# A graph-attention stack: bias by matmul, a shorter score split, elu and plain norms on ScalarE, and new hand-made orders

## The chip, the cores and the metric

One Trainium2 chip, of which the kernel uses one core. The metric is the device time of a launch in microseconds, as the median of several runs. The core has TensorE (PE; its weight loads are PEld), VectorE (DVE), ScalarE (ACT), GpSimd (POOL) and SyncE (SP), which here only issues DMAs. Each works through a queue of its own in order, and they wait for one another by semaphores.

## What is computed

Eight graphs of 1024 nodes with 256 features pass four graph networks (L0 to L3); each result is added to its input and normalised. L1 has three layers, each attention and a hidden layer of 1024. `adj` is a 0/1 matrix with few ones.

```python
# attention, for a in 0..5: L0, the three layers of L1, L2, L3
e = leaky_relu(s_i[:, :, None] + s_j[:, None, :], 0.2)   # s, t: node features by a vector
p = softmax(where(adj, e, -big), axis=2)                 # L1: the diagonal is always allowed; L3: axis=1
agg = p @ moving
# L0, L2: x = layernorm(x + elu(agg)); L3: x = layernorm(x + leaky(agg))
# L1, per layer: h = layernorm(x + agg) * g1 + beta1
#                x = layernorm(h + gelu(h @ W1 + b1) @ W2 + b2) * g2 + beta2
# after L1: x = layernorm(x_before_L1 + x)
```

## The kernel before

**Tiles.** A pass is one attention or one hidden layer of one graph, 16 tiles. There are 9 passes for a graph and 72 in all, 1152 tiles. A tile of attention is a 128x512 block of scores: TensorE writes the mask (`ident_big` by `maskT`, L1270), in L1's layers the diagonal back (`ident_pos` by `maskD`, L1274), and a row term (`pick_r` by `rowr`, L1275) to one of two PSUM banks `vu`; VectorE takes the maximum of two column vectors and adds `vu` to give `xt` (L1751); ScalarE makes `p = exp(xt + t)` (L1455, L1459); TensorE contracts four 128-row chunks of `p` with the features, eight fp32 instructions, to `acc` (L1296, attention 5: L1319). `xt` and `p32` have four buffers each (`RING`). A tile of a hidden layer has six fp16 matmuls (L1336), two gelu (L1464, L1467), a difference on VectorE (L1742) and twelve matmuls (L1350, L1362).

**Halves.** Each pass has two halves of eight tiles (512 nodes). After a half the accumulators `acc` must be read before the next half's first contraction: `take` (L1649) on VectorE, for attention 0 and 4 into `e1` with a division by the row's sum (L1669). For these two, elu follows: `clip` (L1715), exp on ScalarE (L1436), `add_elu` (L1673). Then `norm_stats` (L1615), `rstd` by a power on GpSimd (L1479) and `norm_apply` (L1626): without affine part after attention 0, 4, 5 and the outer sum (L1634), with it elsewhere (L1639, L1644). GpSimd also adds the second bias b2 to `x_cur` ahead of the hidden layer's sum (L1483).

**Scores.** `score_columns` (L1534) makes s and t, `split_scores` (L1544) splits them into three bf16 parts, `rows` and `spread` turn them into rows (L1209, L1217), `maximum` (L1561) finds the largest neighbour of each node, and `make_row_term` (L1596) makes the row term from it. For nodes without neighbours a flag in row 0 of `rowr` adds the mean of the features by two matmuls (L1303, L1304).

**Order.** The graphs go in pairs. In a pair there are twelve slots (0, 1: attention 0 of graph 0 and of graph 1; 2 to 7: attention and hidden layer of L1, layer by layer; 8, 9: attention 4; 10, 11: attention 5). For each slot `PLAN` gives every side step a place among the slot's tiles on each engine that has part in it: `("take", 0, ("att", 0, 1), "D14.625")` runs on VectorE after tile 14 of the slot; `BEGIN` gives the place at which TensorE starts each tile's scores. `timetable` (L774) makes four queues of it, and `run` (L1041) works through them; an engine's instructions are issued in just this order. In the first pair the weights W1, W2 are split to two fp16 parts (L1400, L1695).

**Start.** A first block loads the constants and W0, W3, folds the attention vectors into the weights (L975) and ends before anything else begins; then SP loads x and adj of graph 0 and 1.

Of the kernel before, what the change touches and what calls it, by code (L numbers as in the profile page):

```python
# [5 lines left out]
ALU = mybir.AluOpType  # L6
# [8 lines left out]
P = 128  # L15
WSCALE = 64.0
# [4 lines left out]
SLOPE = 0.2  # L21
# [3 lines left out]
LAYERS = 3  # L25

# [10 lines left out]
    "diag_made": ("D", {"diag": 1}),  # L37
# [6 lines left out]
    "spr_made": ("D", {"row_term": 1}), "rr_ps": ("P", {"rr": 2}), "rr_made": ("A", {"rr": 2}),  # L44
    "acc_free": ("D", {"take": 4}), "elu_min": ("D", {"clip": 1}), "r3_made": ("D", {"scale": 1}),
    "elu_exp": ("A", {"elu": 1}), "hb_made": ("G", {"b2": 1}),
    "l3_copy": ("A", {"l3": 4}), "var_made": ("D", {"stats": 1}), "rstd_made": ("G", {"norm": 1}), "ln_made": ("D", {"norm": 1}),
# [10 lines left out]
        ("mask", 0, (0,), "D-1.96"),  # L58
        ("proj", 0, (0, 0), "A-1.931 P-1.941"),
        ("mask", 0, (1,), "D-1.92"),  # L60
        ("proj", 0, (0, 1), "A-1.897 P-1.912"),
        ("proj", 0, (0, 2), "A-1.862 P-1.882"),
        ("split", 0, (0, 0), "D-1.88"),
        ("proj", 0, (0, 3), "A-1.828 P-1.853"),
        ("mask", 0, (2,), "D-1.84"),
        ("tr", 0, (0, 1), "A-1.793 P-1.824"),
        ("mask", 0, (3,), "D-1.8"),
        ("proj", 0, (0, 4), "A-1.759 P-1.794"),
        ("proj", 0, (0, 5), "A-1.724 P-1.765"),
        ("split", 0, (0, 1), "D-1.76"),  # L70
        ("proj", 0, (0, 6), "A-1.69 P-1.735"),
        ("max", 0, (0, 0, (2, 3)), "D-1.72"),
        ("proj", 0, (0, 7), "A-1.655 P-1.706"),
        ("mask", 0, (4,), "D-1.68"),
        ("rows", 0, (0, 0), "A-1.621 P-1.676"),
        ("t", 0, (0, 0), "A-1.586 P-1.647"),
        ("max", 0, (0, 0, (0, 1)), "D-1.64"),
        ("s8", 0, (0, 0), "A-1.552 P-1.618"),
        ("mask", 0, (5,), "D-1.6"),
        ("mean", 0, (0,), "D-1.52 A-1.517 P-1.588"),  # L80
        ("max", 0, (0, 0, (4, 5)), "D-1.56"),
        ("rows", 0, (0, 1), "A-1.483 P-1.559"),
        ("t", 0, (0, 1), "A-1.448 P-1.529"),
        ("s8", 0, (0, 1), "A-1.414 P-1.5"),
        ("max", 0, (0, 1, (2, 3)), "D-1.48"),
        ("maskT", 0, (0,), "A-1.379 P-1.471"),
        ("maskT", 0, (1,), "A-1.345 P-1.441"),
        ("mask", 0, (6,), "D-1.44"),
        ("maskT", 0, (2,), "A-1.31 P-1.412"),
        ("max", 0, (0, 1, (4, 5)), "D-1.4"),  # L90
        ("maskT", 0, (3,), "A-1.276 P-1.382"),
        ("max", 0, (0, 1, (0, 1)), "D-1.36"),
        ("maskT", 0, (4,), "A-1.241 P-1.353"),
        ("tr", 1, (0, 1), "A-1.207 P-1.324"),
        ("mask", 0, (7,), "D-1.32"),
        ("maskT", 0, (5,), "A-1.172 P-1.294"),
        ("max", 0, (0, 0, (6, 7)), "D-1.28"),
        ("maskT", 0, (6,), "A-1.138 P-1.265"),
        ("max", 0, (0, 1, (6, 7)), "D-1.24"),
# [13 lines left out]
        ("mask", 1, (7,), "D4.5"),  # L113
        ("tr", 1, (0, 0), "A7.5 P6.75"),
        ("take", 0, ("att", 0, 0), "D7.5"),
        ("norm", 0, ("att0", 0), "D10.667 G8.06"),
        ("proj", 1, (0, 0), "A10.091 P8.111"),
        ("proj", 1, (0, 1), "A10.182 P8.222"),
        ("proj", 1, (0, 2), "A10.273 P8.333"),
        ("proj", 1, (0, 3), "A10.364 P8.444"),  # L120
        ("proj", 1, (0, 4), "A10.455 P8.556"),
        ("proj", 1, (0, 5), "A10.545 P8.667"),
# [672 lines left out]
def build(nc, x, adj, W0, a0, attn_w, attn_b, W1, b1, W2, b2, g1, beta1, g2, beta2, W_fc, W_attn, W3, a3, out):  # L795
# [10 lines left out]
    with ctx:  # L806
# [976 lines left out]
```

## Time and profile before

| | us |
|---|---|
| median of 3 runs (3494.31 to 3495.32) | 3495.29 |
| profiled execution | 3489.31 |
| its span, first to last instruction | 3487.5 |
| TensorE busy | 3216.2 |
| VectorE busy | 2935.4 |
| ScalarE busy | 1567.5 |
| GpSimd busy | 310.8 |

Ends of matmuls are modelled and matmuls overlap, so TensorE's busy time holds some time in which nothing is issued. The kernel reads 71.0 MB from HBM and writes 14.7 MB, 25 GB/s over the span: DMA is of little weight but for the start. Sizes of the loads at the start: x of a graph 1024 KB, W0 and W3 256 KB each, a block of adj 512 KB, an attention vector pair 256 KB, 15 constants of 128 KB and 3 of 256 KB, and small ones. In the rows below DVE is VectorE, ACT is ScalarE and POOL is GpSimd; `[n <-X]` is idle time of the engine ahead of the row and what ended it.

### The profile page before, as it was taken

Reading aid. Unit: us, or ns where it says so; the run is one execution under the profiler, and the core shown is the slowest. Engines: PE = TensorE matmul, PEld = TensorE weight load, DVE = VectorE, ACT = ScalarE, POOL = GpSimd, SP = SyncE. Lnnn points to the kernel's source line nnn. Section 1 sums busy time; section 2 is a strip of 40 time slices with the busy share of each in tenths; the row PEclk is TensorE's granted clock in tenths of the full one; section 3 lists DMA queues with packets and bytes.
Section 4 is the critical chain, followed back from the end, with each engine's and each line's share of the span. In section 5 each row is a group of like instructions: output and inputs, shape, how many; then the busy total and the mean of one; then the engine's idle time right before and its main releaser. Section 6 shows DMA issues by size and latency. Waiting matters only on the chain. (4 is left out here: it accounts for less than half of the span.)

```text
span 3487.5 us, 51213 instructions
## 1 busy us (share of the span) xinstructions
PE 3216.2 (92%) x17725; PEld 2296.0 (66%) x17908; DVE 2935.4 (84%) x8645; ACT 1567.5 (45%) x2727; POOL 310.8 (9%) x214
## 2 busy tenths in 40 slices
PE   5899899999999999999998999999999899999997
PEld 3666666666666666666676766666666666666665
DVE  4798888898789888899778988889877998888886
ACT  3434444434544444443454444444445344444443
POOL 0011110100001111110000111111000011111000
PEclk9999999999999999999999999999999999999999
DMA  5100101011100000002010000000200000000000
GB/s 165 45 16 1 49 1 49 1 67 43 37 13 1 1 25 1 37 19 91 13 37 1 1 25 1 37 1 31 79 25 25 1 1 25 1 25 1 1 1 25
DMA packets 43904, 88.92 MB, mean 25 GB/s; under 512 B 5984, under 2 KB 27904, under 8 KB 43648
## 3 DMA queue, kind: packets, MB, share of 16 engines
q1 hardware_dynamic: 43648, 85.65, 7.3%
q8 instruction: 143, 2.34, 0.3%
q14 instruction: 113, 0.93, 0.1%
HBM read 70.96 MB, written 14.68 MB: 25 GB/s over the span
## 5 line engine op out<-in xcount | busy, mean ns | idle before, releaser
L1296 PE MATMUL acc<-feat,p 128*128 128x258 f32 x4096 | 972.5, 388 | 36.3 <-ACT p L1455 32.2
L1296 PEld LDWEIGHTS acc<-feat,p 128*128 128x128 f32 x4096 | 777.0, 192 | 190.5 <-ACT p L1455 48.7
L1455 ACT ACTIVATE p<-xt,st 128x512 f32<-128x512 f32 x640 | 448.3, 720 | 657.3 <-DVE xt L1751 635.1
L1751 DVE SCALAR_TENSOR_TENSOR xt<-s_row,n8t,vu 128x512 f32<-128x512 f32 x768 | 552.6, 745 | 124.5 <-PE vu L1275 71.8
L1336 PE MATMUL vu<-yT,w1h 128*128 128x512 f16 x1536 | 459.5, 381 | 24.6 <-ACT ph L1467 9.1
L1464 ACT ACTIVATE p<-vu,b1c 128x512 f32<-128x512 f32 x384 | 264.0, 688 | 417.5 <-PE vu L1336 410.8
L1573 DVE CUSTOM_DVE_ANT_0 junk<-t_row,mask 128x512 bf16<-128x512 f32 x640 | 440.9, 739 | 3.3 <-ACT t_row L1419 2.1
L1479 POOL TENSOR_TENSOR rstd<-vare,neg_half 128x4 f32<-128x4 f32 x160 | 191.4, 1196 | 2826.5 <-DVE vare L1624 2826.5
L1350 PE MATMUL acc<-w2h,ph 128*128 128x256 f16 x1536 | 357.3, 273 | 1.8 <-DVE x_cur L1665 0.7
L1350 PE MATMUL acc<-w2l,ph 128*128 128x256 f16 x1536 | 357.0, 273 | 0.0
L1270 PE MATMUL vu<-maskT,ident_big 128*128 128x512 fp8e4 x768 | 298.8, 389 | 53.3 <-DVE xt L1751 43.3
L1742 DVE TENSOR_TENSOR pl<-p,ph 128x512 f16<-128x512 f32 x384 | 263.8, 707 | 73.6 <-ACT ph L1467 64.1
L1336 PE MATMUL vu<-yT,w1l 128*128 128x512 f16 x768 | 292.2, 380 | 0.0
L1319 PE MATMUL acc<-feat,p 128*128 128x256 f32 x1024 | 255.6, 400 | 16.8 <-DVE feat L1687 16.3
L1467 ACT ACTIVATE ph<-vu,b1c 128x512 f16<-128x512 f32 x384 | 261.4, 681 | 0.0
L1296 PE MATMUL acc<-x_in,p 128*128 128x258 f32 x1024 | 243.8, 389 | 3.6 <-ACT p L1455 2.2
L1336 PEld LDWEIGHTS vu<-yT,w1h 128*128 128x128 f16 x1536 | 148.3, 98 | 147.8 <-ACT ph L1467 13.6
L1319 PEld LDWEIGHTS acc<-feat,p 128*128 128x128 f32 x1024 | 200.3, 200 | 57.4 <-DVE feat L1687 23.7
L1275 PE MATMUL vu<-rowr,pick_r 128*128 128x512 bf16 x585 | 227.9, 390 | 0.0
L1296 PEld LDWEIGHTS acc<-x_in,p 128*128 128x128 f32 x1024 | 194.9, 193 | 42.3 <-ACT p L1455 6.9
L1362 PE MATMUL acc<-w2h,pl 128*128 128x256 f16 x1536 | 222.6, 273 | 0.0
L1350 PEld LDWEIGHTS acc<-w2h,ph 128*128 128x128 f16 x1536 | 150.2, 98 | 54.8 <-DVE x_cur L1665 3.8
(150 smaller groups left out, 4130.4 us busy)
## 6 DMA issues: line engine op xcount, KB each, us to landing
adj_sb<-in_adj_dram SPq DMA_DIRECT2D x64, 512.0 KB, 4.1
x_in<-in_x_dram SPq DMA_DIRECT2D x8, 1024.0 KB, 6.4
out_dram<-x_cur SPq DMA_DIRECT2D x16, 512.0 KB, 3.0
adj_sb<-in_L_gnn_W_dram SPq DMA_DIRECT2D x6, 1024.0 KB, 6.9
w1h<-w_split SPq DMA_DIRECT2D x9, 512.0 KB, 3.2
w1l<-w_split SPq DMA_DIRECT2D x9, 512.0 KB, 4.2
w2h<-w_split SPq DMA_DIRECT2D x9, 512.0 KB, 6.1
w2l<-w_split SPq DMA_DIRECT2D x9, 512.0 KB, 7.1
```

Source lines behind the costliest of these rows:

```text
L1270: pe.matmul(vu[:, T % 2, :], ident_big[:, :], maskT[g][:, j * N + half * HALF:j * N + (half + 1) * HALF], start=True, stop=False)
L1275: pe.matmul(vu[:, T % 2, :], pick_r[:, :], rowr[g][:, half * HALF:(half + 1) * HALF], start=False, stop=True).then_inc(v_ps, 1)
L1296: last = pe.matmul(acc[:, c, 0:R], p32[:, s, c * P:(c + 1) * P], moving(g, a)[:, j, :], start=(j == 0), stop=(j == NC - 1 and a not in (0, ...
L1319: last = pe.matmul(dst, p32[:, s, c * P:(c + 1) * P], feat[g][:, j, 0:D], start=(j == 0 and ic % 2 == 0), stop=(j == NC - 1), skip_group_c ...
L1336: last = pe.matmul(vu[:, T % 2, :], wt[:, fc, k * P:(k + 1) * P], y[:, fc, half * HALF:(half + 1) * HALF], start=(fc == 0 and i == 0), sto ...
L1350: pe.matmul(acc[:, c, 0:D], ph[:, s, c * P:(c + 1) * P], wt[:, k, :], start=(k == 0 and i == 0), stop=False)
L1455: act.activation(p32[:, s, :], xt[:, A % RING, :], ACT.Exp, bias=t_j).then_inc(p_made, 1)
L1464: act.activation(p32[:, s, :], vu[:, T % 2, :], ACT.Gelu, bias=bias, scale=1.0 / WSCALE).then_inc(p_made, 1)
L1467: act.activation(ph[:, T % FFN_RING, :], vu[:, T % 2, :], ACT.Gelu, bias=bias, scale=1.0 / WSCALE).then_inc(p_made, 1)
L1573: lag(dve.tensor_tensor_reduce(junk[:, c % 2, :], t_row[:, half * HALF:(half + 1) * HALF], m[:, col:col + HALF], 1.0, -3e38, ALU.subtract, ...
L1742: dve.tensor_tensor(pl[:, T % FFN_RING, :], p32[:, T % RING, :], ph[:, T % FFN_RING, :], ALU.subtract).then_inc(pl_made, 1)
L1751: dve.scalar_tensor_tensor(out=xt[:, A % RING, :], in0=s8_row[g][:, half * HALF:(half + 1) * HALF], scalar=n8t[g][:, j:j + 1], in1=vu[:, T ...
```

## The change

- **Second bias.** GpSimd's addition is gone. `b2_rows` holds 64 x b2 in three bf16 parts on partitions 0, 32 and 64; a matmul of ones by it opens each accumulator of a hidden layer. `split_bias` makes the parts, ahead of the first weight of each layer in the first pair.
- **Split.** s and t are split as they are; the factor 0.8 of s moves to ScalarE's copy of the row (`s8`).
- **Row term.** One flag instead of `keep`, fewer operations; attention 5's column maxima have a step of their own (`colmax`), for which only exp waits.
- **Mean.** High and low part of the mean lie in rows 0 and 32 of one tile, with the flag in both: one matmul for two.
- **Diagonal.** It is taken out of `maskT` for L1's layers (`diag`) and put back for attention 4 (`undiag`), on VectorE; the matmul with `ident_pos` is gone.
- **elu.** `grab`: VectorE inverts the sums, ScalarE copies the accumulators with that scale and takes exp; the minimum with 1 is in `add_elu`; `take` and `clip` are gone for attention 0 and 4.
- **Plain norms.** `plain`: VectorE makes -mean x rstd, ScalarE applies scale and bias. `rstd` is doubled, one for each graph of a pair.
- **Start.** The first block loads only W0, W3, the vectors, x of graph 0 and two blocks of adj. The other constants (22 loads) go after x of graph 1 and ahead of adj of graph 1, with a semaphore of their own.
- **Orders.** All of `PLAN` and `BEGIN` is new (the weights' places are not).

```diff
-        ("take", 0, ("att", 0, 0), "D7.5"),
-        ("norm", 0, ("att0", 0), "D10.667 G8.06"),
+        ("grab", 0, ("att", 0, 0), "D7.5 A7.5"),
+        ("plain", 0, ("att0", 0), "D11.5 A11.429 G9.06"),
-        ("mask", 0, (7,), "D-1.32"),
+        ("mask", 0, (7,), "D-1.417"),
...
+                    def load_constants():
+                        for l in range(L):
+                            for k, a in enumerate((g1, beta1, b2, g2, beta2)):
+                                sp_.dma_start(lnc[:, l, k, :], a[l].partition_broadcast(P)).then_inc(const_loaded, 16)
...
-                    load_x(0)
-                    load_adj(0)
+                    load_adj(0, 2)
                     load_x(1)
+                    load_constants()
                     load_adj(1)
...
-                        if a in (1, 2, 3) and j // HC == half:
-                            k = j % HC
-                            pe.matmul(vu[:, T % 2, k * P:(k + 1) * P], ident_pos[:, :], maskD[g][:, j, :], start=False, stop=False)
...
-                                pe.matmul(acc[:, c, 0:R], e_row, mnh[g][:, :], start=False, stop=False)
-                                last = pe.matmul(acc[:, c, 0:R], e_row, mnl[g][:, :], start=False, stop=True)
+                                last = pe.matmul(acc[:, c, 0:R], e_row, mn[g][:, :], start=False, stop=True)
...
                             if k == 0:
                                 wait_accumulator(T, half, c)
+                                pe.matmul(acc[:, c, 0:D], ones_b[:, :], b2_rows[:, l, :], start=True, stop=False)
...
+                        if name == "grab":
+                            half = rest[2]
+                            act.wait_ge(rinv_made, at(rinv_made, "grab", g, *rest))
+                            if e1_read:
+                                act.wait_ge(ln_plain, e1_read[-1])
+                            for c in range(HC):
+                                k = half * HC + c
+                                act.activation(e1[:, c, :], acc[:, c, 0:D], ACT.Copy, scale=rinv[:, k:k + 1]).then_inc(acc_read, 1)
+                            act.wait_ge(acc_read, at(acc_read, "grab", g, *rest))
+                            act.activation(e2[:, :, :], e1[:, :, :], ACT.Exp).then_inc(elu_exp, 1)
+                        if name == "plain":
+                            act.wait_ge(nmr_made, at(nmr_made, "plain", g, *rest))
...
+                            for c in range(HC):
+                                k = half * HC + c
+                                last = act.activation(dst[:, c, :], src[:, c, :], ACT.Identity, bias=nmr[G][:, k:k + 1],
+                                                      scale=rstd[G][:, k:k + 1])
+                            last.then_inc(ln_plain, 1)
...
-                        if name == "b2":
-                            l = rest[0]
-                            pool.wait_ge(tr_ps, at(tr_ps, "tr", g, f"ffn{l}", half))
-                            pool.tensor_tensor(nodes(x_cur[g], half), nodes(x_cur[g], half),
-                                               lnc[:, l, 2:3, :].broadcast_to([P, HC, D]), ALU.add).then_inc(hb_made, 1)
...
                         dve.wait_ge(maskT_made, at(maskT_made, "maskT", g, NC - 1))
+                        dve.wait_ge(v_ps, TILES * (pass_index(g, "att", 0) + 1))
...
+                        for part, cs in diag_parts(u8(maskT[g])):
+                            last = dve.tensor_tensor(part, part, maskD[g][:, cs, :].bitcast(U8), ALU.subtract)
                         last.then_inc(diag_made, 1)
+
+                    def put_diagonal(g):
+                        dve.wait_ge(v_ps, TILES * (pass_index(g, "att", 3) + 1))
...
-                        dve.tensor_scalar(c2[:, 0, cs], st[G][:, 0, cs], 1 - SLOPE, None, ALU.mult)
                         dve.tensor_scalar(n8t[G][:, cs], st[G][:, 1, cs], SLOPE - 1, None, ALU.mult)
-                        link(dve.tensor_copy(c2[:, 1, cs], st[G][:, 1, cs]))
...
+                    def norm_shift(g, name, half):
+                        cs = slice(half * HC, (half + 1) * HC)
+                        dve.wait_ge(rstd_made, at(rstd_made, "plain", g, name, half))
+                        dve.scalar_tensor_tensor(out=nmr[g][:, cs], in0=mv[:, cs, 0], scalar=-1.0, in1=rstd[g][:, cs],
+                                                 op0=ALU.mult, op1=ALU.mult).then_inc(nmr_made, 1)
...
+                    def invert_sums(g, kind, i, half):
+                        dve.wait_ge(tile_done, TILES * pass_index(g, kind, i) + 8 * (half + 1))
+                        dve.reciprocal(rinv[:, half * HC:(half + 1) * HC], acc[:, :, D]).then_inc(rinv_made, 1)
```

## Rows read from the trace of the kernel before

**Rows 1.** The page, part 1: busy time, share of the span, instructions
```profile
PE 3216.2 (92%) x17725; PEld 2296.0 (66%) x17908; DVE 2935.4 (84%) x8645; ACT 1567.5 (45%) x2727; POOL 310.8 (9%) x214
```

**Rows 2.** Table by stage: length, busy (count) by engine, granted clock, DMA share, GB/s
```profile
0.00:20.00 20.00, 0.00 (x0) 0.00 (x0) 3.49 (x30) 0.00 (x0) 0.70 (x6) 1.00 0.74 172
134.70:198.00 63.30, 48.16 (x201) 32.93 (x202) 49.88 (x146) 20.12 (x29) 2.39 (x2) 0.86 0.20 67
1014.30:1064.80 50.50, 43.13 (x201) 30.33 (x202) 47.03 (x147) 16.30 (x27) 2.39 (x2) 0.93 0.00 1
...
1321.70:1405.40 83.70, 81.92 (x488) 58.00 (x491) 73.67 (x214) 40.08 (x62) 9.56 (x6) 1.00 0.00 1
1490.90:1583.20 92.30, 85.77 (x503) 59.46 (x507) 88.01 (x258) 41.78 (x65) 12.44 (x8) 1.00 0.10 29
1583.20:1633.50 50.30, 46.04 (x216) 32.22 (x218) 46.03 (x145) 15.27 (x26) 3.61 (x3) 0.97 0.23 82
1633.50:1692.60 59.10, 54.21 (x261) 40.21 (x265) 51.26 (x141) 28.92 (x63) 2.02 (x2) 0.97 0.14 48
1692.60:1740.00 47.40, 44.17 (x199) 34.16 (x203) 32.47 (x107) 19.75 (x49) 1.01 (x1) 0.93 0.07 23
```

**Rows 3.** The waits: who waited for whom, total, times, longest
```profile
ACT p L1455 <- DVE xt L1751: 635.1, 296, 6.8
```

**Rows 4.** Timeline in slot 1: start, length, engine, line, operation, tiles, shapes, count
```profile
1020.87 5.38 PE L1296 MATMUL acc<-feat,p 128*128 128x258 f32 x24
...
1021.94 1.27 DVE L1524 TENSOR_TENSOR maskD<-maskT,ident_u 128x896 uint8<-128x896 uint8 x2
1023.14 1.37 DVE L1634 TENSOR_SCALAR x_in<-e,mv,rstd 128x256 f32<-128x256 f32 x4
...
1028.55 0.72 ACT L1455 ACTIVATE p<-xt,st 128x512 f32<-128x512 f32 x1 [5.72 <-DVE xt L1751]
...
1033.12 0.27 PE L1303 MATMUL acc<-mnh,rowr 128*128 128x258 f16 x1
...
1033.23 0.27 PE L1304 MATMUL acc<-mnl,rowr 128*128 128x258 f16 x1
...
1034.42 1.66 DVE L1669 TENSOR_SCALAR e<-acc,rinv 128x256 f32<-128x256 f32 x4
```

**Rows 5.** Groups by line: count, busy, mean ns of one, idle before
```profile
L1573 DVE CUSTOM_DVE_ANT_0 junk<-t_row,mask 128x512 bf16<-128x512 f32 x640 | 440.9, 739 | 3.3 <-ACT t_row L1419 2.1
...
L1483 POOL TENSOR_TENSOR x_cur<-x_cur,ln_const 128x1024 f32<-128x1024 f32 x48 | 118.7, 2472 | 344.5 <-PE misc L1172 344.5
L1459 ACT ACTIVATE p<-xt,cbias,keep 128x512 f32<-128x512 f32 x128 | 103.3, 809 | 118.9 <-DVE xt L1751 118.9
...
L1587 DVE SCALAR_TENSOR_TENSOR cmax<-st,cmax 128x8 f32<-128x8 f32 x24 | 12.2, 506 | 0.8
...
L1411 ACT ACTIVATE feat<-misc 128x256 f32<-128x256 f32 x64 | 24.2, 379 | 0.0
...
L1715 DVE TENSOR_SCALAR e<-e 128x1024 f32<-128x1024 f32 x32 | 22.1, 690 | 0.7
...
L1552 DVE TENSOR_SCALAR c<-st 128x4 f32<-128x4 f32 x96 | 16.2, 168 | 36.4 <-ACT feat L1411 23.9 <-ACT x_in L1411 10.4
```

**Rows 6.** Two lines' instructions: duration min/median/max, first and last start
```profile
L1573 DVE CUSTOM_DVE_ANT_0 junk<-t_row,mask x640: 673/685/2842, 52.4 to 3320.1; 128x512 bf16<-128x512 f32 x160
...
L1751 DVE SCALAR_TENSOR_TENSOR xt<-s_row,n8t,vu x768: 725/746/750, 73.5 to 3464.4; 128x512 f32<-128x512 f32 x192
```

**Rows 7.** Timeline of the start
```profile
28.45 0.68 DVE L982 COPY score_v<-acc 128x512 f32<-128x512 f32 x1
...
29.40 0.37 SPq L1080 DMA_DIRECT2D x_in<-in_x_dram  x1
...
35.41 1.97 PE L1172 MATMUL misc<-ident_f,x_in 128*128 128x128 f32 x8 [12.03 <-DMA x_in<-in_x_dram]
...
76.64 3.72 PE L1296 MATMUL acc<-feat,p 128*128 128x258 f32 x16 [0.30 <-ACT p L1455]
```

More of the change, by code:

```diff
@@ L66 @@
[L66 to L87, printed above, removed]
@@ L188 @@
-        ("row_term", 0, (1,), "D14.6"),
-        ("cols", 1, (1, (2, 3)), "D14.8"),
-        ("take", 1, ("att", 0, 1), "D14.9"),
+        ("plain", 0, ("att0", 1), "D1.667 A1.5 G0.06"),
+        ("elu", 0, (0, 1), "D0.333"),
+        ("stats", 0, ("att0", 1), "D0.667"),
+        ("s8", 1, (0, 1), "A3.5 P1.75"),
+        ("cols", 0, (1, (4, 5)), "D3.5"),
+        ("cols", 0, (1, (6, 7)), "D5.25"),
+        ("split", 0, (1, 1), "D5.5"),
+        ("split", 0, (1, 0), "D5.75"),
+        ("rows", 0, (1, 0), "A9.25 P6.4"),
@@ new lines @@
+        ("split", 0, (1, 0), "D5.75"),
+        ("rows", 0, (1, 0), "A9.25 P6.4"),
+        ("rows", 0, (1, 1), "A9.5 P6.8"),
+        ("grab", 1, ("att", 0, 0), "D7.5 A7.5"),
+        ("s8", 0, (1, 0), "A9.75 P8.5"),
+        ("elu", 1, (0, 0), "D9.5"),
+        ("plain", 1, ("att0", 0), "D12.2 A12.25 G10.06"),
+        ("t", 0, (1, 0), "A11.5 P10.667"),
+        ("stats", 1, ("att0", 0), "D11.5"),
+        ("max", 0, (1, 0, (6, 7)), "D12.4"),
+        ("t", 0, (1, 1), "A12.5 P12.5"),
+        ("max", 0, (1, 0, (0, 1)), "D12.6"),
@@ L282 @@
     "slot_2": [
-        ("clip", 1, (0, 1), "D-0.5"),
-        ("elu", 1, (0, 1), "D1.667 A-0.5"),
-        ("cols", 1, (1, (0, 1)), "D1.333"),
-        ("norm", 1, ("att0", 1), "D6.2 G2.06"),
+        ("cols", 1, (1, (2, 3)), "D0.5"),
+        ("plain", 1, ("att0", 1), "D3.333 A3.5 G1.06"),
+        ("elu", 1, (0, 1), "D2.25"),
         ("stats", 1, ("att0", 1), "D2.5"),
-        ("split", 1, (1, 0), "D4.5"),
-        ("rows", 1, (1, 0), "A6.333 P6.375"),
-        ("cols", 1, (1, (4, 5)), "D6.4"),
@@ L668 @@
-        ("scale", 0, (6,), "D12.75"),
-        ("scale", 0, (7,), "D14.5"),
-        ("maskT", 2, (0,), "A18.5 P14.75"),
+        ("grab", 1, ("att", 4, 1), "D0.5 A0.5"),
+        ("plain", 1, ("att4", 1), "D6.333 A6.333 G2.06"),
+        ("scale", 0, (0,), "D2.25"),
+        ("elu", 1, (4, 1), "D2.5"),
+        ("rows", 1, (5, 0), "A4.5 P2.75"),
+        ("scale", 0, (1,), "D2.75"),
+        ("s8", 1, (5, 0), "A6.667 P3.5"),
+        ("split", 1, (5, 0), "D4.25"),
+        ("stats", 1, ("att4", 1), "D4.5"),
```

1340 lines of the change are left out of this document (684 added, 656 removed), and 28 rows, old and new, of the table BEGIN.

## The prediction

> **What bounds the kernel now.** I read the shares of the page first [rows 1], then a table by stage of the second pair of graphs (one "slot" is the passes of one graph in one round; twelve slots are a pair) [rows 2], then the waits [rows 3], then single stretches. TensorE is busy 3216.2 of 3487.5 us, VectorE 2935.4, ScalarE 1567.5. So TensorE leads on average, but the average hides three kinds of slot. In the slots with a hidden layer (1321.7 to 1405.4 is one) TensorE is busy 81.9 of 83.7 us: nothing but fewer matmuls would help. In slot 1 (1014.3 to 1064.8) VectorE is busy 47.0 of 50.5 us and TensorE only 43.1; slots 7, 8 and 9 (from 1490.9, 1583.2, 1633.5) are near that: VectorE 88.0 of 92.3, 46.0 of 50.3, 51.3 of 59.1. In slots 0, 10 and 11 both have room (slot 10, from 1692.6: 32.5 and 44.2 of 47.4) and what is lost goes to hand-overs. The waits say the same: VectorE's score tile xt is what ScalarE's exp waits for, 635.1 us in 296 waits [rows 3]. A stretch of slot 1 shows how [rows 4]: after 1026.1 TensorE has nothing to contract, since VectorE does norms (1.37 us for four operations) and score columns between two score tiles and ScalarE's exp sat idle 5.72 us for its xt. Idle time also drops the granted clock, 0.93 in that slot and 0.86 in the first pair's slot 1 (134.7 to 198.0), between the levels 2.4 and 1.2 GHz [rows 2]; full clock costs 5.38 us for 24 fp32 matmuls, 0.217 each [rows 4].
>
> The profiled execution took 3489.3 us with a span of 3487.5; the median of the runs is 3495.3. I sum against the span and add 7.8 us for what lies between it and the median.
>
> **VectorE loses work.** Instruction counts and durations from [rows 4, 5]. (a) elu's take: 32 halves of four scaled copies, 1.66 us a half, 53 us; and clip, 32 x 0.69 = 22. (b) norms without affine part: 64 halves x 1.37 = 88. They leave a small shift on VectorE, priced by the smallest operation there (L1552, 168 ns): 64 x 0.17 = 11 back. (c) the split loses two operations of 0.17 in 96 splits: 32; the row term loses about 0.4 in 40: 16. (d) The second bias on GpSimd goes, 48 x 2.47. Its VectorE cost shows in lines apart from it: the maximum (L1573) has a median of 685 ns, a mean of 739 over 640 and a maximum of 2842 [rows 5, 6]; a tiny operation (L1587) has a mean of 506 over 24, against 168 for L1552, which is as small. The excess is 54 ns x 640 = 35 us and 0.34 x 24 = 8 us, 43 together, from these two lines alone. L1751, which reads one operand from PSUM, never goes beyond 750 ns [rows 6]: so it is a lock on SBUF operands, not a slow engine. The Trainium skill ("SBUF — State Buffer", the rules on the shared port pair) says that this pair is locked for a whole instruction and that two SBUF inputs on VectorE contend with a GpSimd instruction that reads SBUF. By that rule each of the 48 would hold up one such instruction by about 1.9 us, 91 us in place of 43, and the sum would be some 8 us lower. (e) Added: the diagonal is taken out of maskT and put back, two more uint8 pairs of the kind that costs 1.27 us [rows 4], 8 x 2 x 1.27 = 20. Removed 53 + 22 + 88 + 32 + 16 + 43 = 254, added 31: **VectorE 223 us lighter**, 56 a pair, about 38 of them in slots 0, 1 and 8 to 11.
>
> **TensorE.** Removed: 128 mean matmuls (L1303 and L1304 start 0.11 apart [rows 4], so 14 us) and 192 matmuls against the diagonal (128 columns; half of that interval, 0.055: 11). Added: 192 for the bias, 256 columns, of 16-bit operands like those, 0.11: 21. Net -4 us, all of it on the path.
>
> **ScalarE gains work.** 128 scaled copies from PSUM and 256 shifts, each 128x256. The nearest rows: a plain copy of that size 379 ns, and 809 against 720 ns for a second per-partition operand at 512 columns [rows 4, 5]. I take 379 + 90 = 0.47 for a grab and 0.56 for a shift; bounds are 0.38 and 0.72 (the 512-column exp). With 0.07 overlap that is 51 + 125 = 176 us, ScalarE at 50%. A half's shift is then 2.0 us in ScalarE's queue, a grab 1.7 plus elu's exp, which is there before too, and the exps of the tiles queue behind them. Cover: exp is idle 2.1 us before 296 of its tiles (635.1 / 296) [rows 3], which is just the length of a block. Where the cover is missing TensorE waits up to 2 us. At the hand-over of a half nothing is lost: before, xt of the tile after next waited behind VectorE's 1.66 us take; now its exp waits behind ScalarE's 1.7 and elu's exp. I charge +10 us, between 0 (all covered) and 160 (96 blocks x 1.7). The skill's page "ScalarE: Activation LUTs" speaks against the move: in its rules for kernel authors it gives mul and add to VectorE, and it prices a pointer operand at about 93 ns. By its figures a shift is 585 ns and four take 2.06 us against VectorE's 1.37 here; no number of the sum changes by it, since the place of the time counts, not its length.
>
> **New waits.** grab makes both VectorE (reciprocal) and ScalarE wait on the last matmul of a half; queued behind are one score tile and one exp, as in take. A plain norm has one more hop (GpSimd's power, VectorE's shift of 0.17, ScalarE) ahead of transposes and score columns: in slots 0 and 9 it is some 1 us later, and the new order has other steps there. diag and undiag wait on v_ps of a whole pass, when it is over anyway. colmax frees attention 5's row term from the maxima.
>
> **The slots.** Slot 1: VectorE has 47.0; away go two norms (2.7), two takes (3.7), a clip, two pairs of columns (3.0, to slots 0 and 2), 1.1 of small operations; 1.6 comes: 37.4, below TensorE's 43.1, so 50.5 becomes 44: -6.5. Slot 7 gets three masks and undiag, and loses norms and two locks: -3. Slot 8 (two masks, columns, take, clip, two norms away; 46 to 37): 50.3 to about TensorE's 46.0, -4. Slot 9 (three takes, clips, norms; 51 to 40): -4. Slots 0, 10 and 11, latency bound: -1.5 each. Slots 2 to 6 are as full as the one of 83.7 us, in which TensorE is idle 1.8 [rows 2]; the lock and lighter norms give -6 together. -28 a pair, clock included, -112 for four.
>
> **Start.** The setup waits for all 26 constant loads: VectorE ends it at 29.1, x of graph 0 is issued at 29.4 and transposed at 35.4; the first contraction runs at 76.6 [rows 7]. Now x and two blocks of adj go with the weights: at the 172 GB/s of the first 20 us [rows 2] the 2.0 MB of x, weights and vectors take 12 us, and with VectorE's own 6 us after them the setup ends near 20; the transposes follow at once, 15 us earlier. 22 constant loads (2.7 MB, 16 us at that rate) are moved ahead of graph 1's adj in SP's queue, and VectorE's queue holds graph 1's first masks ahead of the first score tiles: that may take 7 back. Taken: -15, bounds -20 and -5. split_bias (nine linked operations, 3 us) runs three times where VectorE waits for ScalarE's half of the weights anyway: +1.
>
> **Sum.** 3487.5 - 112 - 4 + 10 - 15 + 1 = 3367.5, and 7.8: **3375 us**, -3.4%.
>
> **Rivals.** *Little of it is on the path* (chance 0.15): hidden-layer slots are full, and the others keep waiting on round trips (rows to t, rr to the first score tile), so a third of -112 comes: 3375 + 75 = 3450, 3425 to 3485. For: slot 10, where VectorE leaves 15 us idle and TensorE still 3. Against: slot 1. *More* (0.11): without idle time the clock stays up. Slots 1 and 8 to 10 lose (1 - granted clock) x length = 10 us a pair [rows 2], 40 in all, of which the forecast takes back a quarter; with all of it and the start at its bound 3375 - 30 - 5 = 3340, and down to 3290 if slots 0 to 11 come to TensorE's busy time. *ScalarE becomes late* (0.09): blocks of 1.7 to 2 us fall where the ring of four tiles is empty; 96 x 1.7 = 163 against the gain: 3375 + 153 = 3528. It decides from the point where exp's idle time before a tile is under 2 us, so slots 0, 9 and 11 with ScalarE at half load come first. Within 0.2% of before (7 us, about what a measurement of this kernel can tell from no change), where a late step of the new order eats the gain: 0.03. The forecast itself, 3340 to 3425, has 0.62.
>
> Faster by over 0.2%: 0.62 + 0.15 + 0.11 = 0.88; same 0.03; slower 0.09. The range leaves out the slower case, the upper half of the first rival and half of the second: 3315 to 3460.
>
> **What would show it.** VectorE's busy time 2935 to about 2710, with maxima of L1573's kind under 750 ns everywhere; ScalarE about 1745; slot 1 near 44 us, slot 8 near 46; hidden-layer slots within 2 us of before; the first contraction near 62 us. Wrong if exp's waits turn from xt to ScalarE's own queue, if the gaps ahead of the first score tile grow, or if hidden-layer slots fall much: then the lock cost more than I say.

## The result and the profile after the change

The changed kernel takes 3460.13 us (median of 4, 3459.41 to 3460.36) against 3494.8 for the kernel before (3492.31 to 3495.32): ratio 0.9902, 95% interval 0.9885 to 0.9919. That is 35 us less, where 120 were forecast. It lies just outside the stated range of 3315 to 3460, at its slow end, and it is the place of the rival "little of it is on the path" (3450, 3425 to 3485). The profiled execution has a span of 3457.5 us, 30.0 below the one before.

First the page's busy times, which answer to [rows 1]:

```profile
PE 3224.4 (93%) x17780; PEld 2302.2 (67%) x17780; DVE 2714.8 (79%) x8079; ACT 1735.3 (50%) x3111; POOL 189.0 (5%) x166
```

VectorE lost 220.6 us of busy time (forecast 223), ScalarE gained 167.8 (forecast 176). The loads came out as said; the time did not follow them. The table by stage shows where (columns as in [rows 2]: stretch, length, busy time of PE, weight load, DVE, ACT, POOL, granted clock, DMA share, GB/s). The stretches are slots 0, 1, 5, 7, 8, 9 and 10 of the second pair.

```profile
938.20:1005.10 66.90, 59.65 (x317) 42.70 (x314) 46.02 (x132) 39.21 (x82) 3.93 (x3) 0.92 0.05 16
1005.10:1054.10 49.00, 43.01 (x195) 29.70 (x193) 37.58 (x121) 24.07 (x44) 2.01 (x2) 0.97 0.00 1
...
1306.60:1389.70 83.10, 82.23 (x494) 58.81 (x494) 69.78 (x209) 40.14 (x62) 4.81 (x4) 1.00 0.00 1
1474.30:1569.70 95.40, 88.67 (x510) 60.28 (x510) 82.95 (x245) 43.48 (x70) 6.91 (x6) 0.98 0.11 34
1569.70:1619.60 49.90, 45.78 (x217) 31.76 (x216) 43.92 (x129) 25.82 (x46) 3.39 (x3) 1.00 0.24 86
1619.60:1671.50 51.90, 50.23 (x248) 38.31 (x246) 37.19 (x106) 29.77 (x70) 2.38 (x2) 1.00 0.12 40
1671.50:1718.00 46.50, 43.98 (x206) 33.06 (x207) 32.74 (x107) 25.08 (x60) 1.01 (x1) 0.96 0.07 23
```

Slot 1 is the row to dwell on. VectorE is busy 37.58 us there, where the forecast had worked out 37.4, and TensorE 43.01 of 49.0. Yet the slot is only 1.5 us shorter than before: VectorE's idle time went from 3.5 to 11.4 us, TensorE's only from 7.4 to 6.0. Cut in two, the slot shows why. First the kernel before, cut where TensorE's long waits begin; then the changed kernel, cut where its t row arrives (see below), without the slot's last 3.4 us:

```profile
1014.30:1051.00 36.70, 34.80 (x161) 24.91 (x161) 33.88 (x99) 13.39 (x22) 1.01 (x1) 1.00 0.00 1
1051.00:1064.80 13.80, 8.34 (x40) 5.42 (x41) 13.16 (x49) 2.91 (x6) 1.38 (x1) 0.74 0.00 1
...
1005.10:1034.40 29.30, 29.30 (x138) 21.36 (x137) 18.95 (x60) 14.29 (x26) 2.01 (x2) 1.00 0.01 1
1034.40:1050.70 16.30, 11.60 (x51) 7.92 (x52) 15.74 (x51) 6.41 (x12) 0.00 (x0) 0.90 0.00 0
```

In the changed kernel TensorE never stands still in the first 29.3 us, and VectorE has 10 us of room there that nobody needs. In the next 16.3 us VectorE is full (15.74), with sixteen maxima and the row term in it, and TensorE is busy for 11.60 only. The load was taken off the slot's sum, not off the stretch that TensorE waits in. Summed over the four pairs, in us:

| slots | forecast | measured |
|---|---|---|
| start, to the first contraction | -15 | -10.3 |
| 0 | -6 | +19.5 |
| 1 | -26 | -9.6 |
| 2 to 6 | -24 | -11.9 |
| 7 | -12 | +10.1 |
| 8 | -16 | -0.6 |
| 9 | -16 | -28.9 |
| 10 and 11 | -12 | +1.7 |

The slots give 19.7 us and the start 10.3, together the 30.0 of the spans. Slots 7 to 9 have to be read together: three masks and a split went from slot 8 to 7; a mask, a projection and a block of scaled copies from 9 to 8; and five steps from 9 to 10, which lengthens 7 and shortens 9.

The waits, two lines of them (engine, line, what it waited for: us in total, times, longest):

```profile
ACT p L1477 <- DVE xt L1812: 558.2, 297, 8.0
...
DVE xt L1812 <- PE vu L1274: 191.5, 147, 8.5
```

exp still waits for xt, 558 us against 635 [rows 3], and no less often (297 times against 296). But VectorE in its turn now waits for TensorE's base tile for 191.5 us, which was 71.8 us in 57 waits before. Where VectorE got lighter, it mostly waits longer.

Where a slot ends, two stretches of the timeline show what holds TensorE (start, length, engine, line, operation, count, in brackets the idle time before it and who ended it). The end of slot 1:

```profile
1038.70 0.75 DVE L1812 SCALAR_TENSOR_TENSOR xt<-s_row,n8t,vu 128x512 f32<-128x512 f32 x1
...
1039.36 0.69 DVE L1618 CUSTOM_DVE_ANT_0 junk<-t_row,mask 128x512 bf16<-128x512 f32 x1
...
1043.64 0.69 DVE L1618 CUSTOM_DVE_ANT_0 junk<-t_row,mask 128x512 bf16<-128x512 f32 x1
...
1044.26 0.75 DVE L1812 SCALAR_TENSOR_TENSOR xt<-s_row,n8t,vu 128x512 f32<-128x512 f32 x1
...
1045.10 0.72 ACT L1477 ACTIVATE p<-xt,st 128x512 f32<-128x512 f32 x1 [4.16 <-DVE xt L1812]
...
1045.87 2.60 PE L1295 MATMUL acc<-feat,p 128*128 128x258 f32 x8 [2.87 <-ACT p L1477]
```

Eight maxima, 0.61 apart, stand between the last two score tiles; the last tile's exp waits 4.16 us and TensorE 2.87. None of the sixteen can stand ahead of the t row, which ScalarE copies only at 1034.4, 16 us after the split that it is made from; until then VectorE was idle for 10 us. The end of slot 0:

```profile
994.28 0.19 DVE L1625 TENSOR_TENSOR spr<-resr,spr 128x8 bf16<-128x8 f32 x1
...
994.53 1.04 PE L1226 MATMUL misc<-ident_b,spr 128*33 128x128 bf16 x8 [2.75 <-DVE spr L1625]
...
994.58 1.57 ACT L1441 ACTIVATE e<-acc,rinv 128x256 f32<-128x256 f32 x4 [2.10 <-DVE rinv L1731]
...
996.18 1.06 ACT L1443 ACTIVATE e<-e 128x1024 f32<-128x1024 f32 x1
...
997.15 1.05 ACT L1433 ACTIVATE rowr<-misc 33x512 bf16<-33x512 f32 x2
...
998.35 0.58 PE L1217 MATMUL misc<-rows,pick_s 6*128 6x512 bf16 x1 [2.78 <-ACT rowr L1433]
...
1000.67 4.70 PE L1200 MATMUL misc<-feat,mean_w 128*33 128x258 f32 x16
```

TensorE waits 2.75 us for the row term, then 2.78 for its copy, which stands behind the new block of scaled copies and elu's exp in ScalarE's queue (1.57 and 1.06). The 16 mean matmuls behind it take 4.70 us, at a lower granted clock (last section).

### The profile page after: what moved, and what is told of

It reads as the page before. It is cut to its first block and busy times, and to the rows that moved or that the text cites. A ratio compares the mean times of both kernels' runs of the same rounds, so it can differ in the third digit from the quotient of the medians.

```text
span 3457.5 us, 50881 instructions
## 1 busy us (share of the span) xinstructions
PE 3224.4 (93%) x17780; PEld 2302.2 (67%) x17780; DVE 2714.8 (79%) x8079; ACT 1735.3 (50%) x3111; POOL 189.0 (5%) x166
## 5 line engine op out<-in xcount | busy, mean ns | idle before, releaser
L1812 DVE SCALAR_TENSOR_TENSOR xt<-s_row,n8t,vu 128x512 f32<-128x512 f32 x768 | 551.3, 745 | 225.8 <-PE vu L1274 191.5
L1618 DVE CUSTOM_DVE_ANT_0 junk<-t_row,mask 128x512 bf16<-128x512 f32 x640 | 404.6, 686 | 1.0
L1349 PE MATMUL acc<-w2l,ph 128*128 128x256 f16 x1536 | 364.0, 273 | 0.0
L1274 PE MATMUL vu<-rowr,pick_r 128*128 128x512 bf16 x768 | 295.0, 384 | 0.0
## 6 DMA issues: line engine op xcount, KB each, us to landing
x_in<-in_x_dram SPq DMA_DIRECT2D x8, 1024.0 KB, 5.6
adj_sb<-in_L_gnn_W_dram SPq DMA_DIRECT2D x6, 1024.0 KB, 6.8
```

The source lines that it names most:

```text
L1274: pe.matmul(vu[:, T % 2, :], pick_r[:, :], rowr[g][:, half * HALF:(half + 1) * HALF], start=False, stop=True).then_inc(v_ps, 1)
L1349: pe.matmul(acc[:, c, 0:D], ph[:, s, c * P:(c + 1) * P], wt[:, k, :], start=False, stop=False)
L1618: lag(dve.tensor_tensor_reduce(junk[:, c % 2, :], t_row[:, half * HALF:(half + 1) * HALF], m[:, col:col + HALF], 1.0, -3e38, ALU.subtract, ...
L1812: dve.scalar_tensor_tensor(out=xt[:, A % RING, :], in0=s8_row[g][:, half * HALF:(half + 1) * HALF], scalar=n8t[g][:, j:j + 1], in1=vu[:, T ...
```

## The experiments

Times are medians; the interval is that of the ratio to the kernel before, measured together with it. The kernel before had medians of 3489.8 to 3494.8 us in these comparisons, so differences of a few us between two runs are not certain; where the ratios say something else than the medians, both are given.

**1. The old order with the new operations.** The plan's steps and begins as in the kernel before, each new step where the old one stood (elu's exp comes right behind the scaled copies; the diagonal goes in slots 1, 2, 6 and 7):

```diff
-        ("plain", 0, ("att0", 0), "D11.5 A11.429 G9.06"),
-        ("proj", 1, (0, 0), "A10.5 P8.333"),
+        ("plain", 0, ("att0", 0), "D10.667 A10.667 G8.06"),
+        ("proj", 1, (0, 0), "A10.091 P8.111"),
...
```

> All operations of the changed kernel, in the order of the kernel before (take becomes grab, clip goes, a plain norm stays where the norm was; the diagonal is taken out four tiles into slot 1, of the other graph in slot 2, and put back in slots 6 and 7). Theory O (the operations save what I forecast, and the new order of slots 11, 0 and 1 gives some 55 us of it back, that of slots 7 and 8 some 25): slot 0 is 61 us or less against 66.9, slot 1 about 45 against 49.1, and the time is 3400 or below. Theory R (little of the removed work is on the path, whatever the order): 3445 to 3475. Theory S (the blocks of scaled copies and shifts on ScalarE stand in the path and the new order is what keeps them out of it): 3480 or more.

Measured 3547.31 us, ratio 1.0159 (1.0144 to 1.0175): 55 us slower than the kernel before. Theory O, which I held, falls; S is the one that named 3480 or more. In the third pair slot 1 is 56.3 us against 50.0 before, slot 2 88.8 against 84.6, slot 8 55.2 against 50.2. In that slot 1 (line 1435 is the shift, 1558 a score column, 1460 exp):

```profile
1902.45 2.07 ACT L1435 ACTIVATE x_in<-e,nmr,rstd 128x256 f32<-128x256 f32 x4 [1.82 <-DVE nmr L1664]
...
1904.66 0.42 DVE L1558 CUSTOM_DVE_ANT_0 junk<-x_in,score_v 128x256 bf16<-128x256 f32 x1 [2.24 <-issue]
...
1908.66 0.72 ACT L1460 ACTIVATE p<-xt,st 128x512 f32<-128x512 f32 x1 [4.13 <-DVE xt L1795]
```

The four shifts end at 1904.52, and VectorE, whose next step is the score columns of just these rows and waits for them in the code, stood still for 2.24 us until then (the row names only `issue`); the next xt is behind the columns, and exp waits 4.13 us. Before, norm and columns were neighbours in one queue and nothing waited.

**2. The old order in slots 11 and 0 to 3 alone** (the same edit there).

> The changed kernel with the order of the kernel before in slots 11 and 0 to 3 alone (diagonal taken out in slots 1 and 2). Theory O: slots 0 and 1 give back 8 to 12 us a pair, 3415 to 3430. Theory R: within 8 us of the changed kernel's 3460. Theory S: 3475 or more.

Measured 3489.26, ratio 0.9992 (0.9982 to 1.0001): 29 us slower than the changed kernel, in theory S's range. Slots 0 to 3 are those of run 1 (63.0, 56.4, 89.0, 85.7 in the fourth pair), slots 4 to 10 those of the changed kernel. In the third pair slot 0 is 3.9 us shorter in the old order, but slots 1 and 2 are 7.3 and 3.5 longer: theory O is refuted again.

**3. The diagonal taken out later.**

```diff
 in slot 0:
-        ("diag", 0, (), "D14.929"),
 in slot 1:
-        ("diag", 1, (), "D14.6"),
+        ("diag", 0, (), "D4.2"),
 in slot 2:
+        ("diag", 1, (), "D4.2"),
```

> The changed kernel, in which only the place of the diagonal's removal differs: four tiles into the next slot instead of ahead of that slot's first score tile. At the end of slot 0 of the changed kernel these four operations (2.6 us) run right ahead of the first score tile of slot 1. Theory O: part of the order's loss is this: 2 to 4 us a pair, 3445 to 3453. Theories R and S: under 2 us, since the mean's matmuls (4.7 us) follow on TensorE anyway.

Measured 3473.58, ratio 0.9947 (0.9932 to 0.9961): 13 us slower. No theory had that sign. At the new place the four operations stand between the score columns, and the split is done 15.3 us into slot 1 where the changed kernel has it at 13.0 (second pair); at the old one they stand where TensorE goes through the means anyway. Slot 1 is 50.6 against 49.1. That the later split is the whole cost was not tested apart.

**4 to 8 and 16. Which engine, in which order.** Norms back on VectorE (in the steps of both engines):

```diff
-                            last = act.activation(dst[:, c, :], src[:, c, :], ACT.Identity, bias=nmr[G][:, k:k + 1],
-                                                  scale=rstd[G][:, k:k + 1])
+                            last = dve.tensor_scalar(dst[:, c, :], src[:, c, :], mv[:, k, 0:1], rstd[g][:, k:k + 1],
+                                                     ALU.subtract, ALU.mult)
```

Scaled copies back on VectorE:

```diff
-                                act.activation(e1[:, c, :], acc[:, c, 0:D], ACT.Copy, scale=rinv[:, k:k + 1]).then_inc(acc_read, 1)
+                            dve.tensor_scalar(e1[:, c, :], acc[:, c, 0:D], rinv[:, k:k + 1], None, ALU.mult).then_inc(acc_read, 1)
```

> The changed kernel with the plain norms back on VectorE (four operations of 0.34 us in place of the shift of 0.17), its order as it is. My forecast puts 77 us of VectorE work back, some 30 of them into slots where VectorE was full: 3480 to 3490. Theory R: under 10 us slower, 3462 to 3470. Theory S (256 shifts of 0.59 us on ScalarE stand in the path): 5 to 20 us faster.

> The order of the kernel before again, with the scaled copies and the plain norms back on VectorE; of the change it keeps the bias by matmul, the shorter split and row term, no clip, the diagonal taken out and put back, the start. Theory H (the loss of the first run, 55 us over the kernel before, is hand-overs: VectorE's next step needs what ScalarE now makes, and its queue stands still for 2 us each time): the time falls below the kernel before, 3430 to 3465, about 30 to 60 us for the 113 us of VectorE work that are still gone, less 20 for the diagonal. Theory D (the loss is the diagonal's four operations and the late column term, not ScalarE): 3520 or more.

> The order of the kernel before, plain norms back on VectorE, scaled copies on ScalarE. Theory H with norms as the worse half (64 blocks of 2.1 us that the score columns wait for, against 32 of 1.6): 3480 to 3500. If the scaled copies are the worse half: 3520 or more. Theory D: 3540.

> The changed kernel in its own order with the scaled copies of elu's accumulator back on VectorE (32 halves of 1.4 us and more), norms on ScalarE. My forecast priced these at 42 us of VectorE, some 20 on the path: 3475 to 3485. If the new order hides them on either engine, as it does the norms (plus 6): 3462 to 3470.

> The changed kernel in its own order with scaled copies and plain norms both back on VectorE (119 us of its work). If each alone is hidden by slack that both would share, the two together cost more than the sum of the single ones: 3485 or more; if VectorE's load is nowhere the bound in this order: 3465 to 3475.

> The fourth cell: the order of the kernel before, scaled copies back on VectorE, plain norms on ScalarE. If the two kinds of block cost on their own there (copies 20, norms 50): 3525 to 3532. If a norm's block hurts only where a block of copies has already pushed ScalarE late: 3495 to 3510.

Measured, us (ratio and its interval in brackets; all have the rest of the change):

| | order of the kernel before | order of the change |
|---|---|---|
| both on VectorE | 3477.89 (0.9962, 0.9947 to 0.9977) | 3491.99 (1.0005, 0.9995 to 1.0014) |
| norms on VectorE, copies on ScalarE | 3497.58 (1.002, 1.0011 to 1.0029) | 3465.88 (0.9927, 0.9912 to 0.9941) |
| copies on VectorE, norms on ScalarE | 3535.52 (1.0128, 1.0111 to 1.0145) | 3472.67 (0.9948, 0.9931 to 0.9965) |
| both on ScalarE | 3547.31 (run 1) | 3460.13 (the change) |

What follows. (By the ratios some of these steps differ by up to 4 us.) In the old order the norms on ScalarE cost 50 to 58 us and the copies 12 to 20, by themselves as well as together: the norms' shifts are the worse block, since the score columns stand right behind them. In the new order both together bring 32; the norms have 6 of it when the copies are moved (9 by the ratios) and 19 when they are not. The new order without the moves is 14 us worse than the old one. So neither the moves nor the order is a gain by itself; they make one only together, and then the time is 18 us under the best cell without moves (3477.89 to 3460.13). Run 5 lies in neither range: theory H gave 3430 to 3465, 13 us too low, and D (3520 or more) is out. What it bears out of H is the cause of run 1's loss: 69 us of it come with the blocks on ScalarE. What it refutes is H's size for the gain without them. Run 4 lies in theory R's range, run 6 where the norms are the worse half, run 7 between its two ranges, run 16 at 3.5 us above the first of its. Run 8 is beyond the 3485 named for moves that share slack: one back costs 6 or 13 (9 or 16 by the ratios), both 32 (36).

The cell of run 5 matters most for the forecast. Its page says

```profile
PE 3238.7 (93%) x17780; PEld 2308.1 (66%) x17780; DVE 2843.3 (82%) x8399; ACT 1566.9 (45%) x2727; POOL 190.1 (5%) x166
```

VectorE is 92 us lighter than before, nothing was moved to ScalarE, and the time falls 12 us, of which the start has 8.8. Slots 2 and 6 are longer by 1.9 and 2.8 us a pair, which takes some of the gain back; the diagonal's steps stand there, but no run separates them. Slot 1 has VectorE at 44.96 us in place of 47.03 and takes 50.9 us in the second pair, against 50.4.

**9. The second bias by matmul alone**, on the kernel before:

```diff
+                                pe.matmul(acc[:, c, 0:D], ones_b[:, :], b2_rows[:, l, :], start=True, stop=False)
...
-                            pool.tensor_tensor(nodes(x_cur[g], half), nodes(x_cur[g], half),
-                                               lnc[:, l, 2:3, :].broadcast_to([P, HC, D]), ALU.add).then_inc(hb_made, 1)
```

> The kernel before with one part of the change alone: the second bias by matmul from the split rows, nothing on GpSimd but the power, its order unchanged. My forecast: VectorE 43 us lighter (2935 to about 2892), TensorE 21 us of matmuls more on the path, some 15 to 20 us back in the slots where VectorE was full or the hidden layer's column waited: within 5 us of 3490. If the lock had held up the path in the hidden slots too: 3470 or less. If only the matmuls are on the path: 3505 to 3512.

Measured 3487.09, ratio 0.9988 (0.9978 to 0.9997), as forecast. The page:

```profile
PE 3247.1 (93%) x18100; PEld 2322.1 (67%) x18100; DVE 2883.8 (83%) x8674; ACT 1567.1 (45%) x2727; POOL 189.8 (5%) x166
```

VectorE is 51.6 us lighter although it splits the bias (8 us); GpSimd's additions held it for about 60 us, not 43. The 4 us that this is worth are net of the 192 matmuls that the run adds to TensorE (21 us by the prediction's price), so they give no exchange rate.

**10 and 11. A better order for slots 0 and 1.** In slot 1 of the changed kernel:

```diff
-        ("rows", 0, (1, 0), "A9.25 P6.4"),
+        ("rows", 0, (1, 0), "A5.6 P4.6"),
-        ("t", 0, (1, 0), "A11.5 P10.667"),
+        ("t", 0, (1, 0), "A6.5 P5.7"),
-        ("max", 0, (1, 0, (6, 7)), "D12.4"),
+        ("max", 0, (1, 0, (6, 7)), "D7.6"),
...
```

> The changed kernel, slot 1 and the diagonal laid out anew: rows, t and s8 of the next attention follow the split at once (in the changed kernel rows are made 5.7 us after the split and t 16 us after it), the sixteen maxima are spread two by two between the score tiles from tile 8 on (there, 11 of them stand ahead of the last two score tiles, for which TensorE waits 1.6 and 2.9 us), the diagonal goes where VectorE stands idle. Theory C (the chain columns, split, rows, t, maxima, row term sets slots 0 and 1, not the load of any engine): slot 1 falls from 49.1 to 44 to 46, 3440 to 3450. Theory H (hand-overs to ScalarE's blocks set it): slot 1 within 1 us of 49.1, 3455 or more.

> As the run before, and slot 0 in the order of the kernel before, in which it took 63.0 with the same operations against 66.9 (its projections, split and maxima come two to three tiles earlier). Theory C: 3 to 4 us a pair more, 3425 to 3437. Theory H: the score columns and the norm at the head of slot 1 come late, slot 1 grows by as much, 3450 or more.

Measured 3457.82, ratio 0.9907 (0.9891 to 0.9924), and 3456.05, ratio 0.99 (0.9885 to 0.9915). Slot 1 is 47.5 in the first: 1.6 gained of the 3 to 5 that theory C asked for. The 2.87 us gap named above is gone, but TensorE now waits 0.82, 1.29 and 1.10 us for tiles of exp in the second half of the slot:

```profile
1026.00:1046.00 20.00, 16.67 (x72) 11.58 (x70) 19.31 (x56) 10.08 (x18) 1.01 (x1) 1.00 0.00 1
```

VectorE is full there (19.31 of 20 us): the maxima come earlier and stand between the score tiles. In run 11 slot 0 is 63.7 in the third and fourth pair (65.4 in the second), slot 1 48.4 and slot 2 up to 87.0, and the first contraction comes 3.9 us later: again much of what one place gives another takes. Theory C's times are missed in both runs and theory H's are met, though slot 1 fell by more than the 1 us that H allowed. Neither run can be told from the changed kernel (0.9907 and 0.99 against 0.9902), and no run with the full work beats it by more than the measurement.

**12 to 15. Load taken away, with nothing in its place.** Of a plain norm only one column of one of its four rows of nodes is left (runs 12 and 14), in runs 13 and 15 of elu's scaled copies one column each as well; waits and order stay. The kernels leave out the normalisation, so what they return is not the function. In the kernel before (12, 13) it is VectorE's load, in the changed kernel (14, 15) ScalarE's. Run 12:

```diff
-                            for c in range(HC):
+                            for c in range(HC - 1, HC):
                                 k = half * HC + c
-                                last = dve.tensor_scalar(dst[:, c, :], src[:, c, :], mv[:, k, 0:1], rstd[:, k:k + 1],
+                                last = dve.tensor_scalar(dst[:, c, 0:1], src[:, c, 0:1], mv[:, k, 0:1], rstd[:, k:k + 1],
```

> The kernel before with the plain norms' operations left out: one element a partition in place of four tiles of 256 columns, the waits and the order as they are, nothing moved to ScalarE (so what follows is computed from rows that are not normalised; VectorE about 77 us lighter). This takes the load away without a hand-over. Theory L (my forecast: half of what VectorE loses comes off the path): 3450 to 3460. Theory R (little of it is on the path even when nothing takes its place): 3478 to 3488. Theory H (the load is worth something, and the hand-over eats it) sides with L here.

> As the run before, and the scaled copies of elu's accumulator cut to one column too (VectorE about 120 us lighter than in the kernel before, ScalarE as before). Theory L: 3430 to 3440. Theory R: 3470 to 3485.

> The changed kernel with ScalarE's 256 shifts cut to one of a single column for each half (ScalarE about 125 us lighter, every hop of the chain still there, rows not normalised). If the length of ScalarE's blocks is what slots 0, 1, 8 wait for (theory H): 3430 to 3440, slot 1 46 to 47. If the number of hops is, not their length, or nothing of it: 3450 or more.

> As the run before, and the scaled copies on ScalarE cut to one column (ScalarE about 155 us lighter than in the changed kernel, at the level of the kernel before). Theory H: 3415 to 3430. Hops or nothing: 3445 or more. This is the floor of what any better placing of the two blocks could give with this order.

| run | busy time taken away | time | ratio |
|---|---|---|---|
| 12 | VectorE 70.9 | 3480.02 | 0.9963 (0.995 to 0.9976) |
| 13 | VectorE 101.4 | 3471.96 | 0.9942 (0.9927 to 0.9957) |
| 14 | ScalarE 102.9 | 3455.69 | 0.9897 (0.988 to 0.9913) |
| 15 | ScalarE 128.6 | 3437.09 | 0.9844 (0.9829 to 0.9858) |

Theory L is refuted in both: a microsecond less on VectorE is worth 0.17 us (12.3 / 70.9) and 0.20 (20.4 / 101.4). R holds. Slot 1 of run 13:

```profile
1011.80:1059.70 47.90, 43.11 (x204) 30.30 (x202) 42.12 (x139) 16.48 (x27) 2.38 (x2) 0.96 0.00 1
```

VectorE has 42.1 in place of 47.0 and the slot 47.9 in place of 50.5. In the changed kernel the shifts' length costs 4 us in all (run 14; 2 by the ratios), so theory H's 3430 to 3440 is out there. Shifts and copies together cost 23 (20 by the ratios), with run 15 between its two ranges. Even with both blocks all but gone the time is 62 us above the forecast.

## Why the prediction was wrong

**The step that failed** is "The slots", the sentence on slot 1: "37.4, below TensorE's 43.1, so 50.5 becomes 44", and after its pattern slots 8 and 9. The load was forecast to 0.2 us; the conclusion was wrong that a slot falls to the busy time of the next engine once the fullest one is relieved. Measured, the slot is 49.0. VectorE at 47.0 of 50.5 looked like a bound, and the forecast turned 223 us of load into 112 of time, a half; runs 12 and 13 take load alone away and measure 0.17 and 0.20. The reason that the rows show: 10 of VectorE's 11.4 us of idle time lie in the stretch in which TensorE is full anyway, and the last third of the slot kept what VectorE has to do once the t row is there. That this third is ordered by a chain through all engines (norm, columns, split, rows, t, maxima, row term, its copy, first tile) is argued, not shown: run 10 moved the chain earlier and gained 1.6 of the 3 to 5 us expected.

The prediction's evidence for the bound was misread, too. After 1026.1, it says, TensorE has nothing to contract in the kernel before, since exp stood idle for 5.72 us. But this line of the same stretch lies there:

```profile
1026.52 1.90 PE L1296 MATMUL acc<-feat,p 128*128 128x258 f32 x8
```

TensorE is busy for 4.95 of the 5.00 us from 1024.0 to 1029.0. It was contracting tiles that exp had made earlier, so an idle exp, and VectorE's norm and columns ahead of it, cost it nothing. Of its 7.4 us of idle time in the slot 5.5 fall in the last 13.8 us, where it waits 2.79 us for the row term and 2.18 for a score tile.

The slots with the other terms inside them were to give 105 us and gave 19.7: 85 us, the whole miss. Before those other terms slot 0 is off by 25.5 us, slots 7 to 9 together by 24.6, slot 1 by 16.4, slots 10 and 11 by 13.7, slots 2 to 6 by 12.1. The start's 4.7 too little and the 5.2 by which the median lies nearer its span (2.6 against 7.8) cancel.

**Point by point.** VectorE: 220.6 against 223. The lock is right in kind, since line 1618, the maxima, never goes beyond 694 ns now:

```profile
L1618 DVE CUSTOM_DVE_ANT_0 junk<-t_row,mask x640: 678/686/694, 34.8 to 3295.7; 128x512 bf16<-128x512 f32 x160
```

Its size is 60 us by run 9, between my 43 and the 91 that follow if each of the 48 additions holds one instruction of VectorE to its end. The trace of the kernel before shows why: 31 of the 48 hold one, by 1.7 to 2.2 us each, 62 us in all. The prediction counted two kinds of instruction; four more were held (last section).

ScalarE: the rows are

```profile
L1441 ACT ACTIVATE e<-acc,rinv 128x256 f32<-128x256 f32 x128 | 49.9, 472 | 22.4 <-DVE rinv L1731 22.4
...
L1452 ACT ACTIVATE feat<-feat,nmr,rstd 128x256 f32<-128x256 f32 x64 | 33.1, 589 | 13.3 <-DVE nmr L1681 13.3
```

472 ns for a copy (taken: 0.47) and 589 for a shift (taken: 0.56), 2.06 us for four. The estimate of 585 ns and 2.06 us that the prediction worked out from figures of the Trainium skill ("ScalarE: Activation LUTs", "What ACT_TABLE_LOAD costs": 0.833 ns per element, about 93 ns for a pointer operand) is borne out. The same page's rules for kernel authors give mul and add to VectorE for its speed per element, and the trace agrees (1.37 us for four there); but here the move to ScalarE costs 69 us in the old order and gains 32 in the new one.

"Cover: exp is idle 2.1 us before 296 of its tiles" was wrong as cover. What waits for a block is not the next exp but VectorE, which needs the block's result for its own next step: 2.24 us in run 1. The bounds of that term, 0 to 160, held 69 us, the old order's price (3547.31 less 3477.89); the +10 taken was too low for that order, and for the new one too, in which run 15 puts the blocks' length at 20 to 23 us. So the rival "ScalarE becomes late" named a true mechanism; its 3528 is near run 1's 3547.

Hidden-layer slots: -5.9, -4.1 and -4.5 us in the second to fourth pair against -6 a pair, right; the first pair has +2.7. Split_bias was to cost 1 us; slots 4 and 6 of the first pair are 1.2 and 3.9 longer than before, where later pairs have them 1.4 and 0.9 shorter, some 7 us in all. That this is split_bias is argued; run 9, which has it too, shows 1.2 and 2.9 us more in these two slots of the first pair, 0.6 and 0.7 in the second.

The start:

```profile
16.53 1.94 PE L1172 MATMUL misc<-ident_f,x_in 128*128 128x128 f32 x8 [2.87 <-PEq L892]
...
66.33 3.86 PE L1295 MATMUL acc<-feat,p 128*128 128x258 f32 x14
```

The transposes come 18.9 us earlier than in [rows 7] (forecast 15), the first contraction 10.3; 8.6 are taken back, close to the 7 that the prediction allowed for, which it had then not subtracted from its 15.

"Latency bound" slots: for 10 and 11 the runs do not contradict it (1.7 us longer in all). **Slot 0** was to lose 1.5 and grew by 4 to 6 a pair. Its projections were moved behind ScalarE's new blocks (behind tiles 9 to 11 on TensorE, counted from 0, where they were behind tile 9), and with them all sixteen maxima came behind the last score tile; before, six stood there. Run 11, which undoes this, has 63.7 in the third and fourth pair, run 2 63.0.

**What stays open.** What it would take to free TensorE's last 5 us of idle time in slot 1: with the chain earlier (run 10) 5.8 us stay, with VectorE lighter (run 13) 4.8. Slots 7 to 9 were not traced. Why a slot takes back what its neighbour gains (runs 2, 10, 11) was seen each time, but not traced step by step.

## What to carry to other kernels

Before pricing a lighter engine, ask what each of its pieces of work delays: busy time over slot length says that an engine is full, not that it is the bound. Cut the slot where the engine behind it begins to stand still, and count only the work inside that stretch; an idle engine in the middle of the ring proves nothing while the last one is fed. Cut one piece out of a copy of the kernel, with its waits kept, and measure the exchange rate (here 0.2) before summing loads. A step moved to another engine must be priced at its consumer: if the old engine's next instruction reads the result, the block's length comes back as a wait there, and only a new order in which other work stands between turns the move into a gain.

## What the runs showed of the hardware

The granted clock falls at the end of slot 0. Three stretches around it in the changed kernel (columns as above):

```profile
944.00:952.00 8.00, 8.00 (x37) 4.73 (x36) 5.57 (x20) 3.72 (x7) 2.92 (x2) 1.00 0.00 0
986.00:998.00 12.00, 5.09 (x53) 3.36 (x50) 11.44 (x49) 8.81 (x17) 0.00 (x0) 0.77 0.00 1
998.00:1005.00 7.00, 6.66 (x21) 2.54 (x21) 6.90 (x12) 2.18 (x4) 0.00 (x0) 0.66 0.00 0
```

TensorE is busy 5.09 of 12.0 us with transposes and short matmuls, the granted clock is 0.77 there, and 0.66 in the seven microseconds behind, although TensorE is busy again for 6.66 of them: between the levels of 2.4 and 1.2 GHz. The 16 mean matmuls take 4.70 us in it, where the same 16 take 3.67 in the first of the three stretches, at full clock. A gap is paid for a second time behind the gap.

The lock between GpSimd and VectorE can be read off single instructions. One of GpSimd's additions in the kernel before, and a maximum that started 0.48 us behind it:

```profile
1097.73 2.77 POOL L1483 TENSOR_TENSOR x_cur<-x_cur,ln_const 128x1024 f32<-128x1024 f32 x1 [7.46 <-PE misc L1172]
...
1098.21 2.83 DVE L1573 CUSTOM_DVE_ANT_0 junk<-t_row,mask 128x512 bf16<-128x512 f32 x1
```

The maximum takes 2.83 us in place of 0.685 and ends 0.55 us after the addition: it was held until the addition was over. So it is with all 31 that were held, sixteen maxima and fifteen others: the large ones end 0.55 us after the addition, the small ones 0.02. Those that began right with an addition were held for nearly its whole 2.35 us (2.16 to 2.19). The score tiles (L1751) were not: 17 of them ran beside an addition and took 748 ns at most. The Trainium skill ("SBUF — State Buffer", "Who interferes with whom") states that a VectorE instruction with two SBUF inputs contends with a GpSimd instruction that reads SBUF, and that the one that comes second fully blocks. The trace agrees, for 28 of the 31; the other three (L1517, the mask) read one tensor only.
